# Two O groups per attention unit, the first half's second norm inside attention, and a reordered first stage

## The chip, the cores and the metric

One Trainium2 chip, 8 cores, the same program on each, one batch element per core. No core waits for another; all share the chip's memory. The metric is the device time of the slowest core in microseconds. Three runs of the kernel before gave 2842.6, 2844.8 and 2852.6, median 2844.8.

## The reference, cut to what matters

```
x = L0_attn_x                                  # 8 x 2048 x 2048, one 2048 x 2048 per core
x = x + attn(layernorm(x))                     # 16 heads, 4 key/value heads, head size 128
x = x + ffn(layernorm(x))                      # 2048 -> 8192 -> 2048

attn(x): q, k, v = x @ wq.T + bq, x @ wk.T + bk, x @ wv.T + bv
         q, k = rotary(q), rotary(k)           # by head number, not by token
         p = softmax(q k^T * scale + tril(ones))
         return (p v) @ wo.T + bo
ffn(x):  return gelu(x @ proj1.T + proj1_bias) @ proj2.T + proj2_bias
```

## The kernel before

Everything is kept transposed: features on the 128 partitions, tokens along the row. The 2048 tokens are four blocks (tb = 0 to 3) of TB = 512, or two halves of TH = 1024. One program runs from norm to output; each engine has its own order of instructions, written out by hand, and semaphores are the only ties. The order is what counts: an instruction that waits holds all behind it on its engine, and SP's and GpSimd's DMA issues stand in such orders too.

**First stage** (before 192 us). SP loads x in blocks of 512 tokens (`x_load`, four 1 MB pieces each, tiles `xs`) and the key and value weights (`kv_load`, tiles `ws`, three of them in rotation). Before, the order is x block 0, x block 1, four wk pieces, four wv pieces, x blocks 2 and 3. ScalarE squares the pieces (`squares`), finishes the norm (`spread`) and casts wk (`wk_cast`); VectorE casts x, does `stats` and `normal`, and casts wv. TensorE runs `sums` (norm totals), `keys` and `values` for each block, in the order sums(0), sums(1), keys(0), keys(1), values(0), and so on. Six PSUM banks go round among 32 key and value groups (`kv_free`), so keys(3) cannot start before VectorE has emptied the banks of values_out(2, 0) and values_out(2, 1).

**Q of the first half** (192 to 314 us): 16 heads of 32 matmuls, weights loaded by SP into `ws` and cast by VectorE; ScalarE rotates each head (`qc`, `qr`), three operations; VectorE adds. Largest norms of q and k give a bound per head, from which VectorE makes the exponential's bias `nb` (`bounds`) at the end of this stage and the start of the next.

**Attention** (314 to 1071 us): 64 units, unit u = 16 tb + head. A unit is 8 steps of two key chunks. In the loop over steps s, TensorE writes the scores of step s and, LAG = 3 steps later, the product P·V of step s - 3; w, r = divmod(s - 3, 8) number the unit and the step in it. ScalarE makes P from the scores (six P tiles), VectorE multiplies the diagonal blocks with a triangle (`diag`, L984), for tb = 3 in steps 6 and 7 of a unit, that is at r = 4 and 5 of VectorE's loop, wanted by TensorE's products at r = 6 and 7. VectorE scales a finished unit at r = 0 and copies its transpose back at r = 3 (`turned`). In between TensorE fills its order with one projection group per unit, 16 matmuls of 512 columns in the bank `pj` (`proj`, L886), cut by PROJ = (5, 0, 0, 3, 2, 2, 2, 2) into pieces for r = 0 to 7. Units 0 to 31 take the 32 Q groups of the second half, units 32 to 63 the 32 O groups of the first half. When an O group is done VectorE adds bias and residual at r = 1 (`residual`, L782, result `r1t`), SP stores it to outT (L758) and loads the residual's next input `xr`, 256 KB, two groups ahead (`x_res_load`, L751, two tiles). GpSimd adds up sums and squares (`first_sums`), and issues one cast DMA of 1 MB of feed-forward weights per unit (`cast`, none where k % 8 is 7). SP also loads Q and O weights, 1 MB each, into `wst`, cast by VectorE at r = 3 (`stage_cast`).

**O groups alone** (1071 to 1243 us): the 32 O groups of the second half, in four banks `og` (L1240). The same stage does the first half's second norm: totals (L1262), variance and scale, then eight pairs p of 128 rows each from both halves of the features: SP loads 1 MB back from outT into `r1p` (L1390), VectorE and GpSimd normalise half each (L1175, L1178), and VectorE and ScalarE write seven f16 combinations into XB[0] to XB[6] (L1273, L1325 to L1329), the inputs of the feed-forward's seven-product scheme. VectorE ends the stage with five sums of the first feed-forward weights (`wsum`, L1217, tiles WS).

**Feed-forward** (from 1243 us): groups of seven products over blocks of 1024 x 1024 (L1674), the second half's norm spread through the first of them.

Of the kernel before, what the change touches and what calls it, by code (L numbers as in the profile page):

```python
# [9 lines left out]
F32 = mybir.dt.float32  # L10
# [7 lines left out]
EPS = 1e-5  # L18
# [25 lines left out]
PROJ = (5, 0, 0, 3, 2, 2, 2, 2)  # L44

def build_nc():
# [82 lines left out]
    def v_tile(kc, kv):  # L130
# [25 lines left out]
         for i in range(NP)]  # L156
# [10 lines left out]
          for i in range(2)]  # L167
# [4 lines left out]
    r1p = [at(f"r1p{i}", 128, 2 * TH, F32, RXA + 8 * KB * i)  # L172
           for i in range(2)]
# [4 lines left out]
    mbF = at("mbF", 128, TH, F32, 7 * KB)  # L178
    tF = at("tF", 128, TH, F32, 67 * KB)
# [29 lines left out]
    with es, nc.Block() as block:  # L209
# [76 lines left out]
        with ExitStack() as psA:  # L286
# [6 lines left out]
            def _(sync):  # L293
# [38 lines left out]
            def _(a):  # L332
# [38 lines left out]
                spread(0)  # L371
                squares(1, 0, 4)
                wk_cast(0)
                wk_cast(1)
                spread(1)
                wk_cast(2)
                wk_cast(3)
                a.wait_ge(cst_in, 16)
                keys_out(0)
                keys_out(1)  # L380
# [8 lines left out]
            def _(v):  # L389
# [77 lines left out]
                values_out(2, 0)  # L467
                normal(3, 8, NC_)
                for m in range(1, 4):
                    values_out(2, m)  # L470
# [6 lines left out]
            def _(t):  # L477
# [51 lines left out]
                sums(0)  # L529
                sums(1)  # L530
                keys(0)
# [22 lines left out]
        def cast(g, n):  # L554
# [3 lines left out]
            if n >= 4:  # L558
# [3 lines left out]
                        ).then_inc(wcast[n % 4], 16)  # L562

        with ExitStack() as psB:
# [41 lines left out]
            @block.scalar  # L606
            def _(a):
                a.wait_ge(c_dve, 2)
                for h in range(H):
                    a.wait_ge(q_mm, h + 1)  # L610
                    if h >= 2:
                        a.wait_ge(q_add, h - 1)
                    tile = qp[h % 3]
                    a.activation(qc[h % 2][:], tile[:], AF.Identity,
                                 bias=bqcos[:, h:h + 1],
                                 scale=cos_s[:, h:h + 1])
                    a.activation(qr[h % 2][0:64, :], tile[64:128, :],
                                 AF.Identity, bias=bqssin[0:64, h:h + 1],
                                 scale=ssin_s[0:64, h:h + 1])
                    a.activation(qr[h % 2][64:128, :], tile[0:64, :],  # L620
                                 AF.Identity, bias=bqssin[64:128, h:h + 1],
                                 scale=ssin_s[64:128, h:h + 1]
                                 ).then_inc(q_rot)
# [24 lines left out]
            def _(v):  # L648
                def q_sum(h):
                    v.wait_ge(q_rot, h + 1)  # L650
                    v.tensor_add(qf[:, h * TH:(h + 1) * TH], qc[h % 2][:],
                                 qr[h % 2][:]).then_inc(q_add)

# [14 lines left out]
                for h in range(1, H):  # L668
                    for it in norm_end[h - 1]:
                        largest(it)  # L670
                    q_sum(h - 1)
                    for it in norm_mid[h]:
                        largest(it)
                    if h <= 14:
                        wq_cast(v, h + 2)
                for it in norm_end[H - 1]:
                    largest(it)
                q_sum(H - 1)
                v.wait_ge(n_red, NQF)
                v.tensor_reduce(out=nk[:], in_=nk8[:].rearrange(  # L680
                    "p (k j) -> p k j", j=2), axis=AX.X,
                    op=ALU.max).then_inc(nk_ok)
# [77 lines left out]

        r_add = sem("r_add")
# [24 lines left out]
        def first_sums(g, v):  # L786
# [7 lines left out]
            else:  # L794
# [7 lines left out]
                             r1sq[v % 2][:]).then_inc(f_sum)  # L802

        with ExitStack() as psC:
# [9 lines left out]
            def _(t):  # L814
# [43 lines left out]

                def proj(w, lo, hi):
                    for c in range(lo, hi):  # L860
                        if c == 0:
                            if 1 <= w <= 32:
                                t.wait_ge(pj_out, w)
                            if w > 32:
# [1071 lines left out]
```

## Time and profile before

| | us |
|---|---|
| median of three runs | 2844.8 |
| lowest and highest | 2842.6, 2852.6 |
| the profiled execution, its own time | 2831.5 |
| its span, first to last instruction of the slowest core | 2829.8 |
| spans of the eight cores | 2802.8 to 2829.8 |
| busy: TensorE, VectorE, ScalarE, GpSimd | 2669.4, 1727.1, 1171.9, 968.6 |

A busy time is the sum of an engine's instructions. Matmuls overlap, so a row's mean of one (some 0.38 us for 512 columns) is longer than the distance at which they follow each other; the distance is read from the start times. A row of a timeline gives in brackets how long the engine had been idle before it and who released it.

### The profile page before, as it was taken

The numbers are of one execution on the slowest core, as the hardware profiler recorded it, in microseconds if no ns is written. First come the engines' busy times: TensorE is split into PE (matmuls) and PEld (weight loads), VectorE is DVE, ScalarE is ACT, GpSimd is POOL, SyncE is SP. The second block draws the span as 40 slices with busy tenths as digits, with TensorE's granted clock in tenths as the row PEclk, the third lists the DMA queues.
The fourth block names the chain that finished last, engine by engine and source line by source line (L and its number), as shares of the span: only waits on it lengthen the run. The fifth ranks groups of instructions, "written<-read, shape, count | busy, mean of one in ns | idle before, by whom it ended". The sixth has DMA issues, their size and how long they took to land.

```text
span 2829.8 us, 49236 instructions; the slowest of 8 cores (2802.8 to 2829.8 us)
## 1 busy us (share of the span) xinstructions
PE 2669.4 (94%) x15328; PEld 1326.2 (47%) x15328; DVE 1727.1 (61%) x3000; ACT 1171.9 (41%) x1647; POOL 968.6 (34%) x745
## 2 busy tenths in 40 slices
PE   5999899999899999669999999999999999999999
PEld 2434466566566664224444444444444444444444
DVE  5446566665454335876678878875566565565554
ACT  4314688888688882123223223132132132231221
POOL 0015100000233334542564653743423424425334
PEclk8999999999999999989999999999999999999999
DMA  7529889965888894732883774845926627537355
GB/s 230 179 60 194 171 165 168 169 121 105 164 142 136 131 138 132 185 109 90 214 231 130 262 211 147 272 156 183 308 105 191 227 87 227 178 120 256 131 164 193
DMA packets 92952, 479.77 MB, mean 170 GB/s; under 512 B 8992, under 2 KB 8992, under 8 KB 64160
## 3 DMA queue, kind: packets, MB, share of 16 engines
q1 hardware_dynamic: 67824, 326.13, 37.8%
q0 software_dynamic: 24880, 150.49, 26.6%
q8 instruction: 136, 2.23, 0.3%
q14 instruction: 112, 0.92, 0.1%
HBM read 452.47 MB, written 158.33 MB: 216 GB/s over the span
## 4 chain that ended last, share of the span: by engine, by line
PE 76%; DMA 10%; DVE 6%; issue 3%; POOL 2%; ACT 2%; DVEq 0%; SPq 0%; ACTq 0%; POOLq 0%
PE PB L1674 49%; PE pv L849 7%; PE pj L886 6%; PE sc L831 6%; DMA xr<-xG 5%; PE qp L597 2%; DMA ws<-wqG 2%; PE kvp L506 2%; DMA outT<-ACC 1%; PE kvp L520 1%; PE og L1240 1%; DVE xn L420 1%; DVE r1p L1175 1%; ACT P L967 1%; DVE xn L418 1%
## 5 line engine op out<-in xcount | busy, mean ns | idle before, releaser
L967 ACT ACTIVATE P<-sc,nb 128x1024 bf16<-128x1024 f32 (+4 forms) x832 | 607.9, 790 | 137.1 <-PE sc L831 135.4
L1674 PE MATMUL PB<-XB,WS 128*128 128x512 f16 x2560 | 579.2, 381 | 25.0 <-DVE WS L1217 20.0
L1674 PE MATMUL PB<-Hb,WS 128*128 128x512 bf16 x2560 | 576.6, 380 | 4.3 <-DVE Hb L1511 4.3
L1217 DVE TENSOR_TENSOR WS<-RAW 128x1024 bf16<-128x1024 bf16 x640 | 502.0, 808 | 0.0
L1674 PEld LDWEIGHTS PB<-XB,WS 128*128 128x128 bf16 x2560 | 251.3, 98 | 331.2 <-issue 32.4
L1774 POOL TENSOR_TENSOR m<-m,m 128x512 f32<-128x512 f32 x128 | 178.1, 1391 | 661.5 <-ACT m L1731 661.2
L1674 PEld LDWEIGHTS PB<-Hb,WS 128*128 128x128 bf16 x2560 | 251.0, 98 | 308.8 <-issue 8.3
L849 PEld LDWEIGHTS pv<-vaug,P 128*128 128x128 bf16 x4096 | 268.4, 98 | 102.7 <-issue 13.4
L849 PE MATMUL pv<-vaug,P 128*128 128x129 bf16 x4096 | 309.9, 221 | 7.0 <-issue 3.8
L1724 ACT ACTIVATE m<-PB 128x512 f32<-128x512 f32 x128 | 76.2, 595 | 483.1 <-PE PB L1674 475.0
L1674 PE MATMUL PB<-XB,RAW 128*128 128x512 f16 x1024 | 243.6, 381 | 7.9 <-ACT m L1724 7.8
L1674 PE MATMUL PB<-Hb,RAW 128*128 128x512 bf16 x1024 | 243.8, 381 | 1.2 <-ACT m L1724 1.2
L1564 DVE TENSOR_TENSOR xt<-PB,xt 128x512 f32<-128x512 f32 x64 | 44.2, 691 | 260.2 <-POOL xt L1781 233.9
L1784 POOL TENSOR_TENSOR m<-m,m 128x512 f32<-128x512 f32 x128 | 166.4, 1300 | 27.0 <-ACT m L1738 24.8
L831 PE MATMUL sc<-qf,kbuf 128*128 128x512 bf16 x512 | 153.9, 383 | 11.0 <-ACT P L967 11.0
L886 PE MATMUL pj<-qf,wo 128*128 128x512 bf16 x512 | 144.4, 384 | 19.8 <-DVE r1t L782 16.6
L1674 PEld LDWEIGHTS PB<-XB,RAW 128*128 128x128 bf16 x1024 | 100.3, 98 | 130.8 <-issue 11.9
L1674 PEld LDWEIGHTS PB<-Hb,RAW 128*128 128x128 bf16 x1024 | 100.0, 98 | 123.7 <-issue 4.7
L984 DVE TENSOR_TENSOR P<-P,cst_s 128x128 bf16<-128x128 bf16 x256 | 91.9, 404 | 105.6 <-ACT P L967 105.1
L831 PE MATMUL sc<-qs,kbuf 128*128 128x512 bf16 x512 | 153.8, 382 | 1.0 <-issue 1.0
L1240 PE MATMUL og<-qs,wo 128*128 128x512 bf16 x512 | 119.4, 395 | 29.1 <-DVE r1t L782 29.1
L886 PE MATMUL pj<-xn,wq 128*128 128x512 bf16 x512 | 141.7, 379 | 4.2 <-DVE rr L1027 4.1
(169 smaller groups left out, 3044.4 us busy)
## 6 DMA issues: line engine op xcount, KB each, us to landing
RAW<-p1B SPq DMA_DIRECT2D x64, 1024.0 KB, 5.3
RAW<-p2B SPq DMA_DIRECT2D x64, 1024.0 KB, 5.8
ACC<-outT SPq DMA_DIRECT2D x64, 1024.0 KB, 9.2
outT<-ACC POOLq DMA_DIRECT2D x64, 1024.0 KB, 6.3
p1B<-p1G POOLq DMA_DIRECT2D x32, 1024.0 KB, 14.3
p2B<-p2G POOLq DMA_DIRECT2D x32, 1024.0 KB, 13.3
ws<-wqG SPq DMA_DIRECT2D x19, 1024.0 KB, 14.4
xs<-xG SPq DMA_DIRECT2D x16, 1024.0 KB, 10.7
```

Of the source, the lines that this page charges most:

```text
L506: last = t.matmul(kvp[kv_pos["k", b, kv] % 6][:], wkb[:, c * KVD + kv * 128: c * KVD + (kv + 1) * 128], xn[b][:, c * TB:(c + 1) * TB], sta ...
L831: last = t.matmul(sc[s % 2][:, kk * TB:(kk + 1) * TB], kbuf[:, o:o + 128], q_tile(tb, h), start=True, stop=True)
L849: last = t.matmul(pv[qb // 2][:, qb % 2 * 256: qb % 2 * 256 + 129], P[s % NP][:, o:o + 128], v_tile(2 * j + kk, h // G), start=(j == 0 and ...
L886: last = t.matmul(pj[:], lhs, rhs, start=(c == 0), stop=(c == NC_ - 1))
L967: last = a.activation(P[s % NP][:, lo:hi], sc[s % 2][:, lo:hi], AF.Exp, bias=nb[:, 2 * u + e:2 * u + e + 1], scale=f32(SCALE))
L984: last = v.tensor_mul(blk, blk, etriu)
L1217: v.tensor_tensor(out=WS[n % 2][SUMS.index(k)][:], in0=x, in1=y, op=op).then_inc(wd)
L1240: last = t.matmul(og[n % 4][:], wo[i][:, c * 128:(c + 1) * 128], q_tile(tb, c), start=(c == 0), stop=(c == NC_ - 1))
L1674: last = t.matmul(bank[:], w[:, kc * 128:(kc + 1) * 128], rhs, start=(kc == 0 and k in (0, 1, 2, 6)), stop=(kc == 7), skip_group_check=(k ...
L1724: a.activation(m2[:], P[0][:], AF.Identity, bias=f32(0.0)).then_inc(cp)
L1774: g.tensor_sub(m3[:], m3[:], m2[:]).then_inc(pl)
L1784: g.tensor_add(m1[:], m1[:], m3[:]).then_inc(pl)
```

## The change

It does five things.

1. First stage: SP loads wk before x block 1; TensorE runs keys(0) before sums(1); ScalarE casts wk before the squares of block 1; VectorE empties values_out(2, 1) ahead of the second half of normal(3).
2. Q stage: `bounds` for three of four key heads runs inside VectorE's Q loop; the rotation of head 15 moves into attention, ahead of the exponential of step 2, its addition to step 3.
3. Attention, units 32 to 47: two O groups of the first half per unit, in the banks `pj` and `tbk`, with pieces PAIR for r = 2 to 7 and r = 0. The even group's residual is at r = 5, the odd one's at r = 1 of the next unit. Units 48 to 63 take one O group each, now of tb = 2. `xr` keeps its two tiles.
4. Attention, units 48 to 63: the first half's totals (four fp32 matmuls through `tbk`), its mean and variance on VectorE, Ln and Exp on ScalarE before steps 398 and 405. Then the eight pairs: SP loads pair p behind the residual of unit pair_unit(p) = 50, 52, 53, 55, 57, 59, 60, 62; GpSimd normalises all of it in that unit (`normal_pair`, four operations of 128 x 1024); VectorE takes it up in the unit after: two sums at r = 3 straight into XB[5] and XB[6], three f16 results at r = 6 and two at r = 7 into XF; SP stores these 640 KB to memory two units after the load. Squares for the second half are VectorE's, too.
5. Behind attention 16 O groups alone (tb = 3), their squares on ScalarE as before, five 1 MB loads of XB[0] to XB[4] from memory on SP's queue, the WS sums at the 13th group.

```diff
+PAIR = {2: (0, 6), 3: (6, 11), 4: (11, 16), 5: (0, 4), 6: (4, 8), 7: (8, 11)}
...
                 x_load(0)
-                x_load(1)
                 for p in range(4):
                     kv_load(wkG, p, p)
+                x_load(1)
...
                 normal(3, 0, 8)
                 values_out(2, 0)
+                values_out(2, 1)
                 normal(3, 8, NC_)
...
                 sums(0)
+                keys(0)
                 sums(1)
-                keys(0)
...
-        OG = ([(0, 2), (1, 2), (2, 2), (0, 3), (1, 3), (2, 3)] +
-              [(i, tb) for i in range(3, NC_) for tb in (2, 3)])
+        OG = [(i, tb) for tb in (2, 3) for i in range(NC_)]
...
+        def pair_unit(p):
+            return (50, 52, 53, 55, 57, 59, 60, 62)[p]
...
+        def normal_pair(g, p):
+            R = r1p[p % 2]
+            g.wait_ge(rl[p % 2], 16 * (p // 2 + 1))
+            g.wait_ge(ln2_dve, 8)
+            for k in range(2):
+                cs = slice(k * TH, (k + 1) * TH)
+                g.tensor_mul(R[:, cs], R[:, cs], aF[:]).then_inc(np_)
+                g.wait_ge(np_, 4 * p + 2 * k + 1)
+                g.tensor_add(R[:, cs], R[:, cs], bF[:]).then_inc(np_)
...
+                    if 32 <= u < 48:
+                        t.wait_ge(r_add, 2 * (u - 32) + 2)
...
+                        if 32 <= w < 48 and r >= 2:
+                            odd = r >= 5
+                            lo, hi = PAIR[r]
+                            out_first(2 * (w - 32) + odd, lo, hi)
...
+                    if s == 2:
+                        rotate(a, qp[(H - 1) % 3], H - 1)
...
+                def pair_sums(p, r):
+                    R = r1p[p % 2]
...
+                    if r == 3:
+                        v.wait_ge(np_, 4 * p + 4)
+                        if p == 0:
+                            v.wait_ge(ln2_dve, 8)
+                        v.tensor_add(XB[5][:, cs], B21, B22).then_inc(xs_)
+                        v.tensor_add(XB[6][:, cs], B11, B12).then_inc(xs_)
+                    if r == 6:
+                        if p >= 1:
+                            v.wait_ge(xfo, 32 * p)
+                        v.tensor_copy(XF[0], B11).then_inc(xs_)
+                        v.tensor_sub(XF[1], B12, B22).then_inc(xs_)
+                        v.tensor_add(XF[2], B11, B22).then_inc(xs_)
+                    if r == 7:
+                        v.tensor_sub(XF[3], B21, B11).then_inc(xs_)
+                        v.tensor_copy(XF[4], B22).then_inc(xs_)
...
+                    for p in range(8):
+                        if w == pair_unit(p) + 1 and r in (3, 6, 7):
+                            pair_sums(p, r)
...
-                for v in range(32):
+                for v in range(48):
                     r1_store(sync, v)
-                    if first_o8 + 2 + v < len(stages):
-                        stage_load(first_o8 + 2 + v)
                     x_res_load(sync, v + 2)
+                    m = first_o8 + 2 + v // 2
+                    if v % 2 == 0 and m < len(stages):
+                        stage_load(m)
+                    for p in range(8):
+                        if v - 32 == pair_unit(p) - 49:
+                            pair_load(p)
+                        if v - 32 == pair_unit(p) - 47:
+                            pair_store(p)
...
+                    if 33 <= k <= 48:
+                        first_sums(g, 2 * (k - 33))
+                        first_sums(g, 2 * (k - 33) + 1)
+                    if k >= 49:
+                        second_sum(g, k - 49)
+                    for p in range(8):
+                        if k == pair_unit(p):
+                            normal_pair(g, p)
...
-                for n in range(32):
+                for n in range(16, 32):
                     r1_store(sync, 32 + n)
                     if n < 30:
                         x_res_load(sync, 34 + n)
...
+                    if n % 2 == 0 and n < 26:
+                        first_load((n - 16) // 2)
```

## Rows read from the trace of the kernel before

**Rows 1.** Table by stage: length, busy time (instructions) of PE, PEld, DVE, ACT, POOL; PEclk, DMA share, GB/s.
```profile
0.00:192.40 192.40, 150.62 (x640) 64.68 (x641) 94.35 (x182) 55.62 (x49) 2.95 (x11) 0.91 0.51 166
...
696.70:1071.40 374.70, 351.35 (x3199) 224.67 (x3198) 155.93 (x403) 300.23 (x413) 121.55 (x118) 0.98 0.84 139
1071.40:1243.20 171.80, 122.70 (x526) 52.68 (x524) 133.53 (x130) 32.93 (x52) 94.22 (x51) 0.90 0.61 164
1243.20:2829.80 1586.60, 1561.89 (x7176) 704.06 (x7176) 1031.48 (x1645) 415.23 (x664) 679.81 (x504) 0.99 0.57 183
```

**Rows 2.** Chain of waits, 690 to 1075 us: start, length, what.
```profile
696.69 1.08 PE pj L886 x5
...
725.95 31.01 DMA xr<-xG
...
1070.46 1.08 PE pj L886 x5
```

**Rows 3.** Timeline of PE in units 36 and 56: start, length, instruction [idle before, releaser].
```profile
758.29 1.44 PE L886 MATMUL pj<-qf,wo 128*128 128x512 bf16 x3 [12.00 <-DVE r1t L782]
...
761.89 0.62 PE L849 MATMUL pv<-vaug,P 128*128 128x129 bf16 x8
...
984.38 1.24 PE L886 MATMUL pj<-qf,wo 128*128 128x512 bf16 x5
...
988.39 0.81 PE L886 MATMUL pj<-qf,wo 128*128 128x512 bf16 x3
...
990.35 0.62 PE L849 MATMUL pv<-vaug,P 128*128 128x129 bf16 x8
...
992.99 0.62 PE L849 MATMUL pv<-vaug,P 128*128 128x129 bf16 x8
...
995.19 1.24 PE L886 MATMUL pj<-qf,wo 128*128 128x512 bf16 x5
```

**Rows 4.** Waits of PE, 1060 to 1300 us: us in total, times, longest.
```profile
PE og L1240 <- DVE r1t L782: 29.1, 10, 7.4
PE PB L1674 <- DVE WS L1217: 20.0, 1, 20.0
```

**Rows 5.** Timeline of DVE, first stage: the last wv quarter.
```profile
80.33 1.23 DVE L425 CAST wvb<-ws 128x2048 bf16<-128x2048 f32 x1 [5.12 <-DMA ws<-wvG]
```

**Rows 6.** Timeline of PE, first stage: keys(3).
```profile
161.91 16.84 PE L506 MATMUL kvp<-xn,wkb 128*128 128x512 bf16 x64 [6.65 <-DVE vaug L431]
```

**Rows 7.** Timeline of ACT, from Q to attention.
```profile
314.24 1.20 ACT L614 ACTIVATE qc<-qp,bqcos,cst_s 128x1024 f32<-128x1024 f32 x1 [5.66 <-PE qp L597]
...
322.23 1.28 ACT L967 ACT_TABLE_LOAD   x1 [4.36 <-DVE nb L1067]
```

**Rows 8.** Tile xr, whole span: issue in ns (min/median/max), and from issue to landing.
```profile
L751 SPq DMA_DIRECT2D xr<-xG x64: 328/674/7076, 635.8 to 1231.2; - x64
...
DMA to landing us min/median/max: 3.0/8.3/31.0
```

**Rows 9.** Tile wst, whole span: 29 loads of 1 MB.
```profile
DMA to landing us min/median/max: 5.7/12.2/30.8
```

**Rows 10.** Timeline of DVE in unit 56.
```profile
985.93 0.75 DVE L782 SCALAR_TENSOR_TENSOR r1t<-pj,cst_s,xr 128x512 f32<-128x512 f32 x1
...
990.43 0.50 DVE L984 TENSOR_TENSOR P<-P,cst_s 128x128 bf16<-128x128 bf16 x2 [2.23 <-ACT P L967]
```

**Rows 11.** Timeline of SP's queue in unit 56.
```profile
986.76 0.34 SPq L758 DMA_DIRECT2D outT<-r1t  x1
```

**Rows 12.** Tile r1p, whole span: ns of one (min/median/max), first and last start, form.
```profile
L1175 POOL TENSOR_TENSOR r1p<-r1p,aF x8: 2342/2763/2865, 1109.5 to 1222.7; 128x1024 f32<-128x1024 f32 x8
L1178 POOL TENSOR_TENSOR r1p<-r1p,bF x8: 2338/2604/2616, 1112.0 to 1225.6; 128x1024 f32<-128x1024 f32 x8
...
L1326 DVE TENSOR_TENSOR XB<-r1p x8: 677/679/2827, 1122.4 to 1239.1; 128x512 f16<-128x512 f32 x8
...
DMA to landing us min/median/max: 6.9/10.2/12.3
```

More of the change, by code:

```diff
@@ L171, in build_nc @@
             for i in range(2)]
-    r1p = [at(f"r1p{i}", 128, 2 * TH, F32, RXA + 8 * KB * i)
-           for i in range(2)]
+    r1p = [at("r1p0", 128, 2 * TH, F32, RWQ),
+           at("r1p1", 128, 2 * TH, F32, 43 * KB)]
     aF = at("aF", 128, TH, F32, RXA + 16 * KB)
@@ L371, in _ @@
                 spread(0)
+                for p in range(4):
+                    wk_cast(p)
                 squares(1, 0, 4)
[L373 to L377, printed above, removed]
                 a.wait_ge(cst_in, 16)
                 keys_out(0)
+                spread(1)
                 keys_out(1)
@@ L467, in _ @@
                 values_out(2, 0)
+                values_out(2, 1)
                 normal(3, 8, NC_)
-                for m in range(1, 4):
+                for m in range(2, 4):
                     values_out(2, m)
@@ L608, in _ @@
                 a.wait_ge(c_dve, 2)
[L609 to L623, printed above, removed]
+                for h in range(H - 1):
+                    rotate(a, qp[h % 3], h)
             @block.gpsimd
@@ L648, in _ @@
             def _(v):
[L649 to L652, printed above, removed]
                 def largest(it):
@@ L1093, in stage_cast @@
                         v.tensor_copy(wo[j][:], wst[m % 2][:]).then_inc(wo_c)
-                for kv in range(3):
-                    bounds(0, kv)
                 for s in range(NS + LAG + 6):
@@ L1124, in _ @@
                             turned(w - 1)
-                        if r == 7 and w <= 32:
+                        if 49 <= w and r == 2:
+                            square(v, w - 49)
+                            squares_add(v, w - 49)
+                        if r == (5 if w == 32 else 7) and w <= 32:
                             u = w - 1
@@ L1254, in _ @@
[L1254 to L1265 removed]
+                    if hi == NC_:
+                        last.then_inc(o_mm)
@@ new lines, in _ @@
+                t.wait_ge(ex, NS)
+                t.wait_ge(t_ev, 63)
+                wo_ready(t, NC_ - 1)
+                out_last(16, 0, 15)
+                t.wait_ge(pv_ev, 2 * NU)
+                for qb in range(4):
+                    last = t.transpose(
+                        tbf[:, qb * 128:(qb + 1) * 128],
+                        outt[1][:, qb * 128:(qb + 1) * 128], ident[:])
+                last.then_inc(t_mm)
+                out_last(17, 0, 15)
+                t.wait_ge(t_ev, 64)
@@ L1379, in _ @@
+                for n in range(16, 32):
+                    second_sum(g, n)
             @block.sync
             def _(sync):
[L1381 to L1394 removed]
@@ L1396, in _, with first_load @@
-                for n in range(32):
+                def first_load(j):
+                    if j == 0:
+                        sync.wait_ge(pv_mm, NS)
+                        sync.wait_ge(xs_, 56)
+                        sync.wait_ge(xfo, 32 * 8)
+                    sync.dma_start(out=XB[j][:],
+                                   in_=xbS[:, j * 4096:(j + 1) * 4096]
+                                   ).then_inc(xl[j], 16)
+                for n in range(16, 32):
                     r1_store(sync, 32 + n)
@@ L1428, in build_nc @@
         so = sem("so")
-        xl = [sem(f"xl{j}") for j in range(7)]
         def ev_of(n):
@@ L1791, in _ @@
                             if p == 0:
-                                g.wait_ge(ln2_dve, 9)
+                                g.wait_ge(ln2_dve, 14)
+                                for j in range(5):
+                                    g.wait_ge(xl[j], 16)
                                 g.wait_ge(o_sum, 32)
```

481 lines of the change are left out of this document (253 added, 228 removed).

## The prediction

> **What bounds the kernel now.** I read the page first, whose busy shares are means over stages, then the table by stage [rows 1]. The feed-forward part, behind 1243 us, has TensorE full and is not touched. Three stages have room: the first one (192.4 us, TensorE busy 150.6), the second half of attention (374.7, busy 351.4) and the stage of 32 O groups alone (171.8, busy 122.7). Then the chain of waits in the second half of attention [rows 2]: from one unit's last projection piece to the same piece 32 units later pass 373.8 us, or 11.68 a unit, where an undisturbed unit takes 10.8 [rows 3]; the long pieces of that chain are loads of the residual's input, xr. So 28 to 29 us there are late xr. The waits of TensorE name, for the stage alone, VectorE's residual (29.1 us) and, at its end, VectorE's WS sums (20.0 us) as releasers [rows 4].
>
> **Reordered first stage.** keys(0) moves into the wait for x block 1, but values(0) stays pinned by the last wv quarter, whose load waits for a buffer that VectorE frees behind normal(1) [rows 5]. Only the 12 products of the first value group that need three quarters come earlier: 12 x 0.216 = 2.6 us (0.216 is 1.08 / 5, [rows 2]). values_out(2, 1) now stands ahead of the second half of normal(3): that takes the 6.65 us wait ahead of keys(3), and the slow clock behind it, 16.8 - 64 x 0.216 = 3.0 us [rows 6]. Sum -12 (bounds -15 and 0, if x block 1, now behind four weight loads, comes late).
>
> **Hand-over to attention.** The first exponential waits for rotate(15), three operations of 1.2 us, which starts at 314.2, and for the bounds behind it; its table load starts at 322.2 [rows 7]. After the change both are out of its way and it starts once the first scores are there, about 315.0: 7.2 us sooner. But rotate(15), 3.6 us, now stands ahead of the third exponential, and the first P·V product needs it. 7.2 - 3.6: -4 (bounds -7 and -2).
>
> **O groups.** 16 groups move into attention, one more per unit, on a TensorE that is full there: 16 x 3.45 = +55 (16 matmuls x 0.216), and the four fp32 total matmuls bring 3.4 with them. The stage alone goes from 171.8 to 16 x 3.45 = 55 plus what xr costs there. An xr has 6.9 us of lead then (two groups) and every second one stands behind a 1 MB reload of XB for the first ten groups; I take 10 us (bounds 0 and 25). The 20 us hole ahead of the feed-forward part was VectorE's queue of pair sums and WS sums; both are gone from there, so it is covered by at most 1 us. 55 + 3.4 + 55 + 10 + 1 - 171.8 = -47. The half-clock matmuls behind the hole give back another 2. The Ln and Exp for aF, in front of two exponentials, add about 1 us each of ScalarE: +2.
>
> **xr in doubled units** (32 to 47, now 10.8 + 3.45 = 14.25 us). The late xr of before leave the sum: -29. But an xr is now asked for one unit ahead of its use, not two. In units 33 to 38 the SP queue blocks in stage_load on a VectorE cast at r = 3, with the odd group's xr behind it and behind its 1 MB: asked for some 5 us after the residual, so 9.2 us ahead, plus 2 us until the turn of the next step needs the bank. xr landed in 3.0 to 31.0 us [rows 8]; 1 MB loads on that queue in 5.7 to 30.8, median 12.2 [rows 9]. An xr behind one I put at 16, nearer to the latter: 16 - 11.2 = 4.8, six times, and slower casts for 27 in all (bounds 5 and 55). The other ten units have 14 us of lead at one cast per 14.25 us: nothing.
>
> **The eight pairs** decide. SP loads pair p behind the residual of unit pair_unit(p); GpSimd then multiplies and adds 2 x 1024 columns; VectorE, at r = 3 of the very next unit, waits for all four operations. Behind it in VectorE's order stand the triangle multiplications of that unit (step r = 4 on), which TensorE's product at r = 6 needs. In an undisturbed unit the residual ends at 985.93 + 0.75 = 986.7 [rows 10], the product at r = 6 starts at 992.99 [rows 3], one unit later 1003.8. That leaves 17.1 us. In them must go: the store's issue 0.4 [rows 11], xr's 0.3 to 7.1 (I take 2.7, between the median 0.7 and the upper end, as casts are in flight [rows 8]), the pair's own 0.4, its landing, GpSimd's 2 x (2.34 to 2.87 + 2.34 to 2.62) = 10.2 [rows 12], and 2.5 for two sums of 0.7, the triangle's 0.5 [rows 10] and the hand-overs. Without the landing 16.2 are used. The landing: this very load took 6.9 to 12.3 in a stage without casts, the 1 MB loads beside casts 12.2 in the median; I take 12.2. So 11 us of TensorE waiting for each of six pairs. In the two that follow a pair directly (units 53 and 60) the load ran during the earlier wait, but GpSimd's 10.2 and the rest (12.7, with its own sums a little more) stand against one unit of 10.8: 4 us with VectorE's slowed f16 writes. Each wait also drops the clock: behind the 12 us wait at 758.3, one step (758.29 to 761.89) takes 3.60 us, undisturbed (988.39 to 990.35) 1.96 [rows 3], so 1.6 each. 66 + 8 + 13 = **+87** (bounds: landing 6.9 and fast issues 34, landing 20 and slow ones 160). The late xr of units 48 to 63 hide in these waits.
>
> Here the pages weigh in. The trace shows 256 KB needing 3.0 us or 31.0 [rows 8], which no rate of bytes gives. 
>
> **Sum**: -12 - 4 - 47 - 2 + 2 - 29 + 27 + 87 = +22. The profiled execution took 2831.5 us (span 2829.8, the rest lies around it), so 2853.5 of its kind; the median of the runs, 2844.8, lies 13.3 above it, and I move that by the same: **2867 us**.
>
> **Rivals.**
> (1) The pair is nearly in time: landing 7 us and quick issues, because 14 us units let the casts drain. For it: xr landed in 3.0 us at best, and that very load in 6.9. Against it: even so 3 us and the clock are lost per pair. Then +34 instead of +87 and about 15 less on xr: 2867 - 53 - 15 = 2799, faster. Chance 0.22.
> (2) Transfers become the bound. The second half already shows a DMA share of 0.84 [rows 1]. Units 50 to 62 get 8 x 1.66 MB more, and the doubled ones twice the xr and stores. Landings of 20 us for pairs and xr: pairs +140, xr +50, 2867 + 53 + 23 = 2943. It decides from landings above some 17 us. Chance 0.15.
> (3) VectorE and GpSimd block each other. VectorE's two-input additions took 0.68 us alone and up to 2.83 beside GpSimd's r1p work [rows 12]. If the pairs are otherwise in time, VectorE still loses up to 2 us on each of the four triangle and square operations that meet GpSimd's 10 us, of which TensorE sees about 4 a pair: 2799 + 32 = 2831, on the bound between faster and same. Chance 0.12. The Trainium skill (SBUF — State Buffer, SBUF: two separate sides) has such operations take turns on a port pair, whole instructions long, which is this mechanism.
> (4) Gains and costs meet: the pairs land in 7.5 us (-28), but the stage alone pays its upper 25 us for xr (+15): 2867 - 13 = 2854, no change. Chance 0.08.
> The forecast (2845 to 2900 by its own terms) keeps 0.43.
>
> **Numbers.** About 0.5%, 14 us, is what a measurement of this kernel can tell from no change. Faster: (1), half of (3) and 0.01 of the forecast's lower tail, 0.29. Same (2831 to 2859): (4), the rest of (3) and 0.09 of the forecast, 0.23. Slower: the other 0.33 of the forecast and (2), 0.48. The range takes in most of (1) and a part of (2) and leaves out 0.2: 2796 to 2922.
>
> **What would show it.** Right: behind 1070 us, eight waits of TensorE's P·V products on VectorE's triangle, 8 to 15 us for six of them, VectorE waiting for GpSimd's r1p, GpSimd for the pair's load; a stage alone of 60 to 70 us with no hole behind it; keys(3) without its wait; feed-forward part unchanged. Wrong: pair loads landing under 8 us or VectorE never waiting at r = 3; TensorE waiting mostly for residuals in the doubled units; first products of attention not 4 us sooner.

## The result, and the profile after

The changed kernel took 2892.4 us (median of four runs, 2889.1 to 2894.5), the kernel before 2848.7 in the median of its four: a ratio of 1.0154, 95% interval 1.0119 to 1.0188, so 44 us slower. One of the four runs of the kernel before took 3117.1 us, on a chip that has a slower state in some of its runs; the other three gave 2842.6 to 2852.6, and against their median of 2844.8 the difference is 48 us. The profiled execution after took 2894.5 us, at the upper end of its runs; that of before lay below its own median, so the two profiles differ by 63 us.

Window table of the changed kernel's slowest core, core 6; columns as in [rows 1]: first stage, Q and units 0 to 31, doubled units, units with pairs, then the O groups alone together with the first 7 us of the feed-forward part (its first product is at 1310.1), and the rest of that part.

```profile
0.00:180.40 180.40, 149.63 (x629) 64.27 (x642) 94.72 (x182) 55.86 (x49) 3.92 (x11) 0.93 0.56 177
180.40:696.00 515.60, 485.27 (x3738) 284.05 (x3813) 315.44 (x648) 369.53 (x472) 71.95 (x61) 0.98 0.83 150
700.00:960.00 260.00, 230.34 (x1800) 137.01 (x1831) 106.03 (x217) 150.80 (x202) 114.69 (x105) 0.95 0.79 143
960.00:1238.00 278.00, 181.46 (x1501) 115.30 (x1530) 137.38 (x267) 146.30 (x201) 101.20 (x60) 0.83 0.65 128
1238.00:1317.40 79.40, 66.55 (x329) 31.56 (x333) 39.72 (x60) 16.30 (x27) 33.12 (x21) 0.95 0.68 211
1317.40:2892.00 1574.60, 1552.81 (x7088) 702.62 (x7160) 1031.46 (x1641) 413.75 (x663) 678.13 (x504) 0.99 0.59 185
```

The reader is to see the fourth row: TensorE is busy 181 of 278 us, at a mean granted clock of 0.83, in a stretch that had little idle time and nearly the full clock before ([rows 1], second row: 351 of 375 busy, 0.98).

The boundaries of the next table are instants of the trace: first Q product, first scores, first P·V product, VectorE's first reciprocal (L1130) of a unit, first og product, first PB product. "Before" and "after" are the slowest cores of the two profiles; "again" are medians over the eight cores of a second profile of each kernel, both taken on another chip, that of the last experiments.

| us | before | after | before again | after again |
|---|---|---|---|---|
| first stage | 192.4 | 180.4 | 191.9 | 178.6 |
| Q of the first half | 122.0 | 120.0 | 120.0 | 120.0 |
| first scores to first P·V | 14.3 | 10.6 | 14.3 | 10.6 |
| from there to unit 31's end | 367.8 | 382.5 | 374.8 | 368.2 |
| units 32 to 47 | 198.8 | 264.3 | 197.3 | 255.8 |
| units 48 to 62 | 165.4 | 276.2 | 166.3 | 263.5 |
| unit 63 to the first og product | 10.7 | 17.9 | 10.2 | 18.2 |
| O groups alone | 171.8 | 58.2 | 169.1 | 58.8 |
| feed-forward part | 1586.6 | 1582.8 | 1579.8 | 1583.2 |

The O groups give back 110 to 114 us; the doubled units cost 59 to 66, the units with pairs and the one behind them 105 to 118. The waits of the changed kernel's core 6, 985 to 1250 us (engine, line, releaser: us in total, times, longest):

```profile
POOL r1p L883 <- DMA r1p<-outT: 86.6, 6, 18.3
PE pv L932 <- DVE P L1121: 83.3, 6, 22.9
...
DVE XB L1220 <- POOL r1p L885: 69.5, 6, 17.2
...
DVE XFa L1225 <- DMA xbS<-XFb: 16.6, 2, 11.3
PE pv L932 <- DVE outt L1139: 15.3, 4, 10.5
```

They form a ladder, each wait the cause of the next: the pair's load, GpSimd, VectorE, and TensorE's P·V product, which wants the triangle that stands behind VectorE's sums. The last two rows are one more: VectorE waits for the store of the previous pair's f16 tiles, and TensorE for the output behind it. The chain of waits shows one pair (start us, length, what; pieces under 0.15 us are left out; an L number is a line of the changed kernel):

```profile
1115.90 0.76 DVE r1t L855
1116.72 0.34 SPq L790
1117.15 0.40 SPq L783
1117.64 7.36 SPq L1343
1125.05 0.50 SPq L1347
1125.64 9.98 DMA r1p<-outT
1135.81 2.35 POOL r1p L883
1138.30 2.34 POOL r1p L885
1140.64 2.31 POOL r1p L883
1143.08 2.34 POOL r1p L885
1145.90 1.76 issue
1147.65 0.68 DVE XB L1221
1148.33 0.41 DVE P L1121 x2
1148.88 1.02 PE pv L932 x8
```

From the residual's end (1116.66) to the P·V product 32.2 us pass, where 17.1 were to be had. 8.9 of them are SP's queue ahead of the load: the residual's store, xr, and the previous pair's two f16 stores, of which one issue alone took 7.36.

The six waits on the triangle in these 83.3 us are not alike. Two of them, 22.2 and 22.9 us, are over half of the sum. They belong to the pairs of units 52 and 59, the two behind which another pair follows in the very next unit. VectorE's timeline at the second of them, and one unit later, where GpSimd has no pair in work:

```profile
1184.97 4.50 DVE L1220 TENSOR_TENSOR XB<-r1p 128x512 f16<-128x512 f32 x1 [17.21 <-POOL r1p L885]
1189.40 2.82 DVE L1221 TENSOR_TENSOR XB<-r1p 128x512 f16<-128x512 f32 x1
1192.14 5.18 DVE L1121 TENSOR_TENSOR P<-P,cst_s 128x128 bf16<-128x128 bf16 x4
...
1204.63 0.68 DVE L1220 TENSOR_TENSOR XB<-r1p 128x512 f16<-128x512 f32 x1
1205.23 0.68 DVE L1221 TENSOR_TENSOR XB<-r1p 128x512 f16<-128x512 f32 x1
1205.93 0.49 DVE L1121 TENSOR_TENSOR P<-P,cst_s 128x128 bf16<-128x128 bf16 x2
```

The same two sums and first triangle products take some 10 us there instead of under 2, while GpSimd adds its own sum and then normalises the next pair (from 1186.57 on). On every core of both profiles the first sum took 4.5 us in these two units.

The first stage is as it was meant to be; keys(3) follows without a wait, in 13.98 us instead of 16.84 [rows 6] (timeline of PE):

```profile
152.76 13.98 PE L509 MATMUL kvp<-xn,wkb 128*128 128x512 bf16 x63
```

### The profile page after: what moved, and what is told of

Same layout as the page of the kernel before. It is cut to its first block, busy times and chain, and to the rows that moved or that the text cites. A ratio compares the mean times of both kernels' runs of the same rounds, so it can differ in the third digit from the quotient of the medians.

```text
span 2892.9 us, 49063 instructions; the slowest of 8 cores (2867.6 to 2892.9 us)
## 1 busy us (share of the span) xinstructions
PE 2669.1 (92%) x15099; PEld 1336.5 (46%) x15328; DVE 1728.5 (60%) x3021; ACT 1154.9 (40%) x1616; POOL 1003.0 (35%) x761
## 4 chain that ended last, share of the span: by engine, by line
PE 71%; DMA 11%; DVE 5%; POOL 4%; issue 4%; SPq 3%; ACT 2%; DVEq 0%; ACTq 0%; POOLq 0%
PE PB L1769 49%; PE pv L932 4%; PE sc L914 4%; PE qp L643 4%; DMA xr<-xG 3%; PE pj L1000 3%; DMA wst<-wqG 2%; DMA r1p<-outT 2%; PE kvp L523 2%; PE pj L956 1%; ACT P L1104 1%; DMA xs<-xG 1%; PE kvp L509 1%; POOL r1p L883 1%; POOL r1p L885 1%
## 5 line engine op out<-in xcount | busy, mean ns | idle before, releaser
L932 PE MATMUL pv<-vaug,P 128*128 128x129 bf16 x4096 | 319.6, 225 | 108.3 <-DVE P L1121 83.3
L932 PEld LDWEIGHTS pv<-vaug,P 128*128 128x128 bf16 x4096 | 275.9, 100 | 212.9 <-issue 123.4
L1819 ACT ACTIVATE m<-PB 128x512 f32<-128x512 f32 x128 | 76.2, 596 | 483.0 <-PE PB L1769 475.0
L914 PE MATMUL sc<-qf,kbuf 128*128 128x512 bf16 x450 | 141.5, 386 | 12.6 <-ACT P L1104 7.8
L1121 DVE TENSOR_TENSOR P<-P,cst_s 128x128 bf16<-128x128 bf16 x256 | 97.7, 429 | 84.6 <-ACT P L1104 84.1
L914 PE MATMUL sc<-qs,kbuf 128*128 128x512 bf16 x449 | 142.7, 388 | 3.6 <-ACT P L1104 1.0
L1627 DVE TENSOR_TENSOR xt<-PB,m 128x512 f32<-128x512 f32 x64 | 44.1, 690 | 167.1 <-ACT hT L1839 167.1
L1826 ACT ACTIVATE m<-PB 128x512 f32<-128x512 f32 x128 | 76.4, 597 | 138.3 <-PE PB L1769 137.1
## 6 DMA issues: line engine op xcount, KB each, us to landing
ws<-wqG SPq DMA_DIRECT2D x19, 1024.0 KB, 11.5
```

What stands on the lines that cost most here:

```text
L914: last = t.matmul(sc[s % 2][:, kk * TB:(kk + 1) * TB], kbuf[:, o:o + 128], q_tile(tb, h), start=True, stop=True)
L932: last = t.matmul(pv[qb // 2][:, qb % 2 * 256: qb % 2 * 256 + 129], P[s % NP][:, o:o + 128], v_tile(2 * j + kk, h // G), start=(j == 0 and ...
L1121: last = v.tensor_mul(blk, blk, etriu)
L1819: a.activation(m2[:], P[0][:], AF.Identity, bias=f32(0.0)).then_inc(cp)
L1826: a.activation(m3[:], P[1][:], AF.Identity, bias=f32(0.0)).then_inc(cp)
```

## Experiments

They ran in three groups, each on a chip of its own and each with its own runs of the kernel before, to which its ratios stand: first the early pair load, GpSimd's cut and the two edits for xr; then the parts up to unit 31, the late casts and the mends with late casts; last the two kernels again and the other two sets of mends. These chips scatter more than the first one did, and the changed kernel itself ran in the last group alone. So the stages of the profiles (medians over eight cores) are set beside "after again", and stage lengths carry the argument more than ratios.

**The two kernels again.**

> The kernel before, unchanged, for a second profile, since the changed kernel's units 0 to 31 took 377 to 383 in its own profile and 366 to 376 in later ones. Theory A (16 us are the scatter of runs, as the casts fall): this profile has cores at 370 and more where the first one of before had 364 to 368 on most; the first Q product 191 to 193. Rival B (the shorter first stage brings the late weight loads): every core but the slowest one stays at 364 to 368.

> The changed kernel, unchanged, on the chip of the other runs, so that their ratios have one of their own to stand against. Expected: 1.010 to 1.018 of the kernel before, units 32 to 47 252 to 264, 48 to 62 262 to 270, stage alone 59, and units 0 to 31 anywhere from 366 to 382.

Changed kernel: 1.0132 (1.0081 to 1.0183). The kernel before took 374.8 us (365 to 377 by core) up to the end of unit 31, as slow as many a core of the changed one: rival A. What looked like 15 us of loss there is scatter of late weight loads.

**The first stage, and all changes up to unit 31, alone** (patches of the kernel before, one profile each; of the first patch, the orders of SP and TensorE).

```diff
                 x_load(0)
-                x_load(1)
                 for p in range(4):
                     kv_load(wkG, p, p)
+                x_load(1)
...
                 sums(0)
+                keys(0)
                 sums(1)
-                keys(0)
```

> The kernel before with the reordered first stage alone. Theory A (as predicted): its first Q product starts 12 us sooner than in a profiled run of the kernel before (192.4 there, so 174 to 182), keys(3) without its wait; all stages behind it as before, and no late weight loads in units 4, 5 and 13. Rival B (the extra 16 us of units 0 to 31 in the changed kernel come with the casts, which meet the weight loads at another phase once the first stage is shorter): units 0 to 31 take over 372 us here too, instead of 365.

> The kernel before with the reordered first stage, the last rotation and the bounds moved (the hand-over to attention) and nothing of the O groups. Theory A: first P·V product 10.6 us behind the first scores instead of 14.3, but unit 0 takes 13.4 instead of 11.2, since the rotation, its sum and the casts now stand inside it, so 1.5 us of the 3.7 stay; the rest of units 0 to 31 as before (365). Rival B: weight loads land over 30 us in unit 4 or 13 here as well, and the stretch takes over 372; then it is this reordering that brings them and not the run.

The first Q product came at 179.4 us (174.2 to 181.9), 12.5 sooner than before again. First scores to first P·V: 14.3 and 10.6. In unit 0 the second kernel took 13.4 us where the first took 11.2, so of the 3.7 us 1.5 stay. Up to unit 31 both took 374 to 375 us, which would be rival B if the kernel before had not taken 374.8 as well.

**The pair's load one unit earlier.**

```diff
-                        if v - 32 == pair_unit(p) - 49:
+                        if v - 32 == pair_unit(p) - 50:
                             pair_load(p)
```

> One edit to the changed kernel: each pair's load stands one unit earlier in SP's queue (behind the residual of the unit ahead), the rest is as it was. Theory A (one unit, 17.1 us, is too short for landing plus 10 us of GpSimd): the load lands before GpSimd gets to it, GpSimd starts behind its own sum, and of the 17.1 us only 13 to 14 are used; TensorE's waits on the triangle (83.3 us) and on the turn behind the pair go down to under 20, units 48 to 62 take 185 to 200 us instead of 267, the kernel about 2892 - 75 = 2815 (ratio to the kernel before 0.99). Rival B (transfers are the bound of that stretch): the same bytes pass in the same stretch, landings stay at 12 us and more and xr becomes the wait; at most 20 us go, 2872. Rival C (VectorE and GpSimd slow each other): GpSimd's four operations still meet the triangle of the same unit and about 30 us of the 100 stay, 2835 to 2850.

Ratio 1.0006 (0.9956 to 1.0056). Units 48 to 62 took 227 us (after again 263.5), the unit behind 10.2 (18.2): 44 us less. Theory A holds in kind, but not its 185 to 200: the waits on the triangle are still 31 to 44 us by core, and those at the output 4 to 20. The chain of this kernel's core 3 shows why:

```profile
1050.69 0.76 DVE r1t L855
1051.52 0.34 SPq L790
1051.95 7.52 SPq L783
1059.57 20.45 DMA r1p<-outT
1080.21 2.35 POOL r1p L883
...
1108.94 16.14 DMA r1p<-outT
```

Asked for earlier, the load took longer: 10 to 15 us in the median of a core and up to 28.5, against 7.6 to 11.5 in the two profiles of the changed kernel. Part of the lead is lost again to the casts, as rival B says.

**GpSimd's part cut.** The kernel leaves out nearly all of the first half's second norm.

```diff
-                cs = slice(k * TH, (k + 1) * TH)
-                g.tensor_mul(R[:, cs], R[:, cs], aF[:]).then_inc(np_)
+                cs = slice(k * TH, k * TH + 8)
+                g.tensor_mul(R[:, cs], R[:, cs], aF[:, 0:8]).then_inc(np_)
...
-                g.tensor_add(R[:, cs], R[:, cs], bF[:]).then_inc(np_)
+                g.tensor_add(R[:, cs], R[:, cs], bF[:, 0:8]).then_inc(np_)
```

> The changed kernel with GpSimd's four normalising operations of each pair cut from 1024 to 8 columns each (it leaves out nearly all of the second norm of the first half; loads, sums and stores stay). It splits the price of a pair between GpSimd and the landing. Theory A (both stand in series ahead of the triangle; GpSimd 10.2 of some 27 us): the waits lose about 9 us a pair, units 48 to 62 take 267 - 70 = 195 to 205, the kernel 2892 - 65 = 2827 (0.993). Rival B (landing and slow issues are the larger part, 20 us and more): 30 to 45 us of waiting stay behind the pairs' loads, 230 or more for these units, 2855. Rival C (the shared access of VectorE and GpSimd slows VectorE): more than the 10 us a pair goes, and VectorE's two-input operations near the pairs go from over 1.5 us to 0.7.

Ratio 1.0005 (0.9953 to 1.0057); units 48 to 62 took 239.6 and the unit behind 12.3, 30 us less, not 65 to 70, and the O groups alone took 67.5 instead of 58.8. Waits of its core 2, 985 to 1250 us:

```profile
POOL r1p L884 <- DMA r1p<-outT: 96.6, 8, 19.6
...
DVE XFa L1226 <- DMA xbS<-XFb: 34.9, 2, 22.3
PE pv L933 <- DVE outt L1140: 31.2, 2, 21.5
```

Rival B: the landing bounds all eight pairs now, and the f16 stores take a good part of what GpSimd gave. Rival C holds as well: of the 64 triangle products of this stretch none took over 0.34 us on any core, where the slowest of the changed kernel took 2.43.

**The casts out of the pairs' units.** 13 of GpSimd's casts move from units 49 to 62 to every third feed-forward group, 2 to 38.

```diff
-                    if k % 8 != 7:
+                    if k % 8 != 7 and k < 49:
                         g.wait_ge(ex, 8 * k + 1)
                         cast(g, n)
...
+                    if n % 3 == 2 and n < 41:
+                        cast(g, 51 + n // 3)
```

> The changed kernel with the last 13 of GpSimd's 64 weight casts (2 MB read and 1 MB written each) taken out of units 49 to 62 and issued in the feed-forward part, one at every third group; pairs and xr stay where they are. Theory A (a pair's load is stretched from about 7 to 20 us and more by the casts beside it, and SP's issues of 4 to 9 us come from the same crowd): landings of 5 to 8 us, SP issues under 1 us, units 48 to 62 come from 267 to 190 to 205 (GpSimd's 10 us still too tight for 17.1, a few us a pair), the feed-forward part within 3 us of 1582; the kernel about 2820. Rival B (the pair's load is slow of itself: 1 MB read back from where it was just written, or the XF stores and r1 stores beside it): landings stay over 14 us and the stretch over 240. Rival C: the casts come back as waits of the feed-forward part, which gets over 20 us longer.

Ratio 1.0134 (1.0054 to 1.0215). Units 48 to 62 took 225.5 us, 38 less, the unit behind 20.4, 2 more, and the feed-forward part 1617, 34 more: rival C, with theory A half right. Tile views, 960 to 1240 us, of the changed kernel (core 6): SP's issues of the f16 store and of xr (ns, min/median/max), and, below each, from issue to landing,

```profile
L1343 SPq DMA_DIRECT2D xbS<-XFa x7: 388/603/8053, 1025.1 to 1224.5; - x7
DMA to landing us min/median/max: 3.8/6.2/14.6
...
L783 SPq DMA_DIRECT2D xr<-xG x16: 360/403/6928, 960.7 to 1237.0; - x16
DMA to landing us min/median/max: 3.2/9.4/13.6
```

and of this one (core 2):

```profile
L1343 SPq DMA_DIRECT2D xbS<-XFa x8: 395/408/413, 1026.2 to 1219.5; - x8
DMA to landing us min/median/max: 3.9/4.8/5.4
...
L783 SPq DMA_DIRECT2D xr<-xG x22: 358/385/7188, 962.1 to 1237.9; - x22
DMA to landing us min/median/max: 3.1/4.4/9.7
```

Without casts beside it, no issue of a store of XFa took SP over 0.41 us (8.05 before), and on no core did one of these f16 stores take over 0.51; xr landed in 4.4 us instead of 9.4, though one xr issue still took 7.2. The 1 MB pair loads hardly changed (10.1 to 9.5).
**The doubled units.** First, the weight load behind the odd xr:

```diff
-                    if v % 2 == 0 and m < len(stages):
+                    if v % 2 == 1 and m < len(stages):
                         stage_load(m)
```

> One edit to the changed kernel: in units 33 to 38 the 1 MB weight load is issued behind the odd group's xr (odd v) and no longer ahead of it (even v). Theory A (the odd xr is held behind the blocked weight load): units 32 to 47, which take 262 us where 16 x 14.2 = 227 would do, come to 235 to 240; the kernel 22 to 27 us faster than the changed one, about 2867 (ratio 1.007). Rival B (the xr transfers are slow in themselves, next to the casts): the stretch keeps 255 to 262 and the time stays within 7 us of the changed kernel's (1.013 to 1.017).

Then, in the changed kernel again, three xr tiles (one of them in the place of `bvrep`, unused by then), every load one group earlier (the edit without its declarations):

```diff
-            if v >= 2:
-                sync.wait_ge(r_add, v - 1)
-            sync.dma_start(out=xr[v % 2][:],
+            if v >= 3:
+                sync.wait_ge(r_add, v - 2)
+            sync.dma_start(out=xr[v % 3][:],
```

> One edit to the changed kernel: three xr tiles instead of two, each load one group earlier, everything else as it was. Theory A (the late xr cost about 35 us in units 32 to 47 and another 5 to 8 in the stage alone, the pairs are a separate cost): VectorE's wait for xr, 82 us in the changed kernel, falls under 25; units 32 to 47 take 232 to 240, the O stage 55 to 57, units 48 to 62 stay within 10 us of 267; the kernel 2892 - 32 = 2860 (1.005). Rival B (transfers are the bound): asking sooner brings nothing sooner, VectorE's wait for xr stays over 60 us, the time within 8 us of 2892.

Ratios 1.0108 (1.0060 to 1.0155) and 1.0066 (1.0018 to 1.0115). Units 32 to 47 took 242.8 and 241.2 us, 13 and 15 less than after again (by core 241 to 246 and 235 to 245, against 251 to 269); the ratios alone could not tell either from the changed kernel's 1.0132. Undisturbed they would take 15.6 + 14.6 + 14 x 14.2 = 229, so 27 us are late xr there. Each mend takes half of it, and both together, in the table further down, take no more than one. Waits of core 6, 700 to 965 us, in the changed kernel

```profile
DVE r1t L855 <- DMA xr<-xG: 54.3, 11, 10.9
```

and in the one with the weight load moved:

```profile
DVE r1t L855 <- DMA xr<-xG: 26.0, 4, 9.0
```

What stays is one unit of 22 to 29 us on most cores. On one core read of each kernel with all mends, VectorE waits 13 us there for an xr that landed 30 us after its issue; the stores and weight loads issued around it took 20 to 29 us as well. The stage alone took 55.5 us with three tiles (55.9 at most), which is 16 x 3.45 and no wait; with two it was 58.8.

**All mends together**, first with the casts in the feed-forward part, then with the casts where they were, then with the 13 casts in feed-forward groups of the first projection only. The pair's stores now stand directly behind its sums:

```diff
                     for p in range(8):
-                        if v - 32 == pair_unit(p) - 49:
+                        if v - 32 == pair_unit(p) - 50:
                             pair_load(p)
-                        if v - 32 == pair_unit(p) - 47:
+                    for p in range(8):
+                        if v - 32 == pair_unit(p) - 48:
                             pair_store(p)
...
+                LATE = (1, 3, 5, 7, 17, 18, 20, 21, 23, 33, 35, 36, 38)
...
+                    if n in LATE:
+                        cast(g, 51 + LATE.index(n))
```

> All mends together: the pairs' loads one unit earlier and their stores behind the sums at once, three xr tiles, the weight load behind the odd xr, and the 13 casts in the feed-forward part. Theory A (landing beside casts is the common cause): units 32 to 47 take 232 to 240, units 48 to 62 172 to 180, the O stage 56, the rest as the changed kernel; 2892 - 25 - 92 - 4 = 2771 on the chip of the first comparison, a ratio of 0.965 to 0.980 to the kernel before. Rival B (VectorE's and GpSimd's shared access remains): 48 to 62 keep 195 or more, ratio 0.985 to 0.99. Rival C (what stays are slow transfers without casts): VectorE waits for xr or GpSimd for the pair's load over 30 us in all.

> The mends of the run with late casts (pair loads one unit earlier, stores behind the sums at once, three xr tiles, weight load behind the odd xr), but with GpSimd's casts where the changed kernel has them. Theory A (gains of separate waits add up: pair loads -40, xr and order -23 to -25, stage alone -3, turn behind unit 62 -6): units 32 to 47 take 240, units 48 to 62 220 to 228, the feed-forward part 1582 again; 70 us below the changed kernel, ratio to before 0.987 to 0.995. Rival B (with xr asked for sooner the pairs' loads meet more traffic): 48 to 62 stay over 232, ratio about 1.00.

> The run with all mends and late casts again, but the 13 casts stand only at groups of the first projection, where no sum is stored and loaded (13 of the groups 1 to 38). Theory A (the 32 us that the late casts cost in the feed-forward part are ACC stores and loads of 16 us each in series, held up by the casts): the feed-forward part comes to 1585 to 1592, the rest as with late casts (243, 198, 56); ratio to before 0.978 to 0.985, the fastest of all. Rival B (a cast costs there wherever it stands, through the RAW loads or GpSimd's own issue): the feed-forward part keeps 1605 or more, ratio 0.99.

| | ratio (95%) | units 32 to 47 | 48 to 62, the unit behind | stage alone | feed-forward |
|---|---|---|---|---|---|
| casts late | 0.9919 (0.9888 to 0.9949) | 243.4 | 198.7, 10.8 | 56.0 | 1610.7 |
| casts in place | 0.9904 (0.9867 to 0.9940) | 242.2 | 223.3, 18.5 | 55.5 | 1579.9 |
| casts at first-projection groups | 0.9795 (0.9752 to 0.9839) | 243.2 | 198.7, 10.2 | 56.7 | 1593 to 1630 |

The last one is the fastest, 2.0% below the kernel before: the idea pays once the pairs have their lead and the casts are elsewhere. Of what was expected, 172 to 180 us for units 48 to 62 did not come: 198.7 is 32 above the kernel before's 166.3. It is rival B of the first of these three runs, VectorE and GpSimd. With the late casts GpSimd waits for no pair's load and VectorE for no f16 store any more, on all eight cores; the only waits of TensorE over 1 us are for the triangle, 21.5 to 23 us in all. Its products (core 6, 960 to 1250 us), and TensorE's wait for them:

```profile
L1122 DVE TENSOR_TENSOR P<-P,cst_s x56: 275/285/2448, 970.3 to 1144.3; 128x128 bf16<-128x128 bf16 x56
...
PE pv L933 <- DVE P L1122: 23.0, 8, 4.4
```

On every core 19 of the stretch's 64 triangle products took over 1 us, up to 2.45, and each of the 19 overlapped one of GpSimd's operations on a pair; the kernel with GpSimd's part cut had none. Another 5 us of the 32 lie in the first three units, with the totals; the rest is the slower clock behind the waits (0.95 to 0.97 in the mean of these units, 0.97 to 1.00 before). No run took GpSimd's part out of a mended kernel, so the price of that overlap is read from the waits.

In the first row the late casts cost another 27 us in the feed-forward part, which had been expected as in the changed kernel. The third row has the ratio that theory A expected, but not its 1585 to 1592 us: theory A there fails by the profile, whose execution was slow for its kernel (2818 us, against 2784 to 2791 in four others). The clock tells why in part (core 3; columns as in [rows 1]):

```profile
1615.00:1620.00 5.00, 5.00 (x25) 2.23 (x23) 5.00 (x6) 0.00 (x0) 4.71 (x4) 1.00 0.99 326
1620.00:1625.00 5.00, 2.38 (x12) 0.87 (x9) 5.00 (x6) 0.00 (x0) 4.86 (x3) 0.97 0.17 57
1625.00:1630.00 5.00, 2.09 (x6) 0.73 (x7) 5.00 (x6) 2.61 (x5) 3.80 (x4) 0.50 0.63 135
...
1640.00:1645.00 5.00, 5.00 (x21) 2.08 (x20) 1.66 (x4) 1.19 (x2) 2.07 (x2) 0.81 0.59 131
```

On this core the clock stood at 0.81 from there to 1780 us at least, with TensorE busy all the time, and the feed-forward part took 1630 us; cores 2, 4 and 5, with the same 0.81, took 1623 to 1627. Cores 0, 1, 6 and 7 kept 0.94 and more (1640 to 1800 us) and took 1593 to 1606, so 13 to 26 us of the casts' price stay without it. What brought the 0.81 on is not shown.

## Why the prediction came out as it did

The forecast, slower at 2867 us in 2796 to 2922, and its sum of +22 against a measured +44 for the runs: the sign and the main mechanism were right, and the term of the pairs was some 20 us too small. By its own steps:

- **First stage**, -12: right (-12.0 between the slowest cores of the profiles, -12.5 in the kernel with that part alone).
- **Hand-over**, -4: the first P·V product came 3.7 us sooner, but the step forgot where the moved rotation, its sum and the later norms go: 2.2 us of it came back in unit 0.
- **O groups**, -47: it put the stage alone at 66 us; it took 58 to 59. The term for xr there, 10 us, was 3.3, by the 55.5 us of the kernel with three tiles. Of the 20 us hole ahead of the feed-forward part a wait of 2.5 us was left, for the last residual.
- **xr in doubled units**, +27: the size was right, 27 us in the second profile, 35 on the slowest core of the first. The cause was half right: moving the weight load took away 13 of the 27, not all.
- **Eight pairs**, +87: right in mechanism, too small in size, and this is the step that failed most. From the second profiles the units 48 to 63 up to the first og product cost (263.5 + 18.2) - (166.3 + 10.2) = 105 us more; 3.4 of it are the totals, and some 5 us of late xr of before lay in there as well, so the pairs cost some 107. The waits on the triangle had been put at 66 + 8 = 74 and measured 64 to 85 by core, but that agreement is luck, made of parts that were off both ways. In the medians of the second profile the four pairs with nothing close behind (units 50, 55, 57, 62) cost 5.8 to 14.8 us each, 34 in all against 44. The two with another pair directly behind (52 and 59) cost 20 each against 11: the step had put the slowed VectorE into the second pair of such a couple, at 4 us, where it is the first one whose sums and triangle run beside GpSimd's work on the second. The landing was put at 12.2 and was 7.6 to 11.5 in the median of a core; SP's queue ahead of it was put at 3.1 and took 8.9 in the pair shown. The step had left the previous pair's two f16 stores out of that queue, and it had left out what follows from VectorE's wait for those stores, 7 to 22 us more by core at the output (L1139). What remains, some 20 us, is slower steps (the granted clock was 0.83 to 0.85 in the mean of units 48 to 62, and 0.97 to 1.00 before), for which the sum had 13.
- **Feed-forward part**, -2, and **Ln and Exp**, +2: 3 to 9 us more for the former between medians of the profiles; the kernel before alone differed by 5 between its two, so the term is not settled.
- **The rivals.** That transfers bound the stretch (2943) was half true: the queue and the small transfers wait for the casts, but taking them away gave 36 us of the 105. That the pair is nearly in time (2799) did not happen here: GpSimd waited 68 to 89 us for the loads, and none only with the loads asked for earlier and the casts gone. VectorE and GpSimd blocking each other (2831) is real: in this kernel it shows in the two couples of pairs, and in the mended kernels with late casts all that TensorE waits for in these units over 1 us is the triangle.
- **The rule of the Trainium skill on turns between queues** (DMA: Bandwidth & Descriptors, Queues, rings and completion order) had backed a landing of 12.2 against 7.5 by bytes. Measured were 7.6 to 11.5, between them.

Not settled: why the transfers around the one late unit of the doubled ones take 20 to 30 us, and where exactly a cast costs in the feed-forward part.

## What to carry to other kernels

When a load, a second engine's work and a third's are to fit into one unit of a full engine, write down that budget with everything that stands ahead in the issuing queue, stores of the step before included: this change failed on that row and not on the work that it moved. Give such a load its lead first and clear the bulk transfers beside it second; one without the other gave 44 and 36 us, both together with the mends for xr turned +1.3% into -2.0%. Then look at which instructions of the two helping engines run at the same time: VectorE's 0.28 us products took 2.4 beside GpSimd's work on a pair, and with two pairs in neighbouring units this added some 8 us to a wait. And take a second profile of the kernel before when a stage that was not touched seems to move by 15 us.

## What the runs showed of the hardware

- A load asked for a unit earlier, beside the casts, took up to 28.5 us, and 10 to 15 in the median of a core where it had been 7.6 to 11.5, so lead does not come back one for one.
- VectorE's triangle products, 0.28 us each, took up to 2.43 beside GpSimd's 1024-column operations, and 0.29 at most with those cut to 8 columns (tile P, 1000 to 1200 us, first core 6 of the changed kernel, then core 2 of the cut one). The Trainium skill (SBUF — State Buffer, SBUF: two separate sides) has the two engines take turns on a shared port pair, and the trace agrees.

```profile
L1121 DVE TENSOR_TENSOR P<-P,cst_s x40: 277/284/2429, 1016.0 to 1197.0; 128x128 bf16<-128x128 bf16 x40
```

```profile
L1122 DVE TENSOR_TENSOR P<-P,cst_s x48: 276/282/293, 1009.7 to 1196.6; 128x128 bf16<-128x128 bf16 x48
```

- In the fastest kernel's profile the granted clock fell to 0.81 and stayed there while TensorE was busy without a break, behind two short gaps at 1620 to 1630 us, on four of eight cores by their mean clock (0.974 to 0.975, the others 0.982 to 0.984).
